# The first phase's loop rotated: four weighted score blocks at a trip's end, position picks behind them

## The chip, the core and the metric

The kernel runs on one core of a Trainium2 chip, as one program. The core's engines work from their own instruction streams and meet at semaphores: PE (matrix products), DVE (vector), ACT (scalar functions), POOL (GpSimd) and SP, which issues most DMAs. The metric is the time of one execution on the device in microseconds. Times of rows count from the start of the profiled execution's span.

## The reference

Two blocks of a gated cross-attention network run on 64 batches of 128 tokens with 128 features, each with a context of 120 rows; 16 heads of 64. The first block's attention is a cosine attention without a softmax, its feed-forward part a shared expert with the two best of eight experts by a sigmoid router. The second block's attention is a causal softmax attention, its feed-forward part a smaller router over eight experts.

```
x = x + tanh(g_xattn[0]) * cosine_attention(layernorm(x), ctx, ctx)   # ln, W_in, 16 heads, W_out
x = x + tanh(g_ffn[0])   * moe_top2_of_8(layernorm(x))                # shared expert + routed ones
x = x + tanh(g_xattn[1]) * softmax_attention(layernorm(x), ctx, ctx, mask, causal)
x = x + tanh(g_ffn[1])   * moe_grouped(layernorm(x))

attn  = (q @ k.T) / (|q| |k| + 1e-8);   out = attn @ v                # the cosine attention
probs = sigmoid(x @ Wr.T + rb);  scores, idx = top_k(probs, 2)        # the first router
out   = shared(x) + sum over the two experts of scores * expert(x)
```

## The kernel before, in words

The 64 batches are worked on in 16 groups of four (G = 16, NB = 4). The program is a list of sections; each is a list of stages, run once or as a hardware loop, and every engine has one function a stage (`t_` for PE, `v_` for DVE, `a_` for ACT, `p_` for POOL, `s_` for SP). The order of work on an engine is the order in which its functions stand in the section; nothing is planned at run time. `(stage, k)` in a list means the stage works on the group k after the trip's own. Results in PSUM pass through numbered jobs: a consumer waits on a count of `a_full`, `d_full` or `m_full`, a producer that needs the bank again on `a_done`, `d_done` or `m_done`.

The sections are these. OPEN (0 to 63 us) prepares group 0. ATTN0 is the first phase's loop of 15 trips (63 to 1101 us). A trip holds, in order: N (loads of the next group); L0B (attention of this group: 16 score blocks of four heads, each multiplied by 1 + tanh of its scale, written as `pT` by DVE, L1272; attention outputs and output projection; and, woven in, the layer norm of the next group's input, whose rstd POOL makes in `input_norms`, L767 to L778, and DVE applies at L1167); L0A (projections of the next group, values, squares for the norms); F0K (router and shared expert of this group, and the transposed keys of the next); Q (POOL's bias add to the next input, L809); F0Y (shared expert's down product, counts of rows for each expert, picks of the two positions and gates); W (POOL's eight indirect scatters of this group's rows to their experts' regions, L819 to L825).

ROUTED (1101 to 1176) does what is left of the last group, makes the table of expert blocks (RT), fills eight blocks behind the regions' ends with zeros (the zero pads, L625) and loads the first rows (XF). EXPERTS is a loop of six trips of 12 blocks of 256 rows (to 1386). TURN (to 1436) stores the last block (XL), loads positions, gates and the kept x of group 0 (H), gathers its two expert rows for each token and adds them (G: `gather` L852 to L855, `combine`), and makes queries, keys, values and the first four masked score blocks of the second phase (QA, QB). FIRST1 and ATTN1 (to 2520) are the second phase, CLOSE its last group.

Names that matter below: `prob` are the router's sigmoids; `rank` counts the experts that beat each; `sel` marks rank below 2; `hid` is the product of the shared expert's two halves; POOL's `scale_values` multiplies the next group's values by the key norms (L797), behind a wait for `sel`; `place` counts the steps of the picks; `held` is a copy that ends them; `places` (L1458 to L1466) works out where the rows of a group stand among the experts' outputs.

## Time and profile before

| what | value |
|---|---|
| time of the kernel, median of 3 runs | 2622.91 us (2621.18 to 2625.0) |
| the profiled execution's own time | 2615.97 us |
| its span | 2614.4 us |
| PE busy, mean granted clock | 2236.5 us (86%), 0.927 |
| DVE, ACT, POOL busy | 1737.4 (66%), 1539.8 (59%), 1172.3 us (45%) |
| first phase: OPEN, ATTN0, ROUTED | 0 to 1176 us |
| experts | 1176 to 1386.4 us |
| TURN, second phase | 1386.4 to 2614.4 us |

The span runs from the first to the last instruction of the profiled execution. The profiled execution lies 6.94 us below the median of the runs. The granted clock is the share of full speed at which PE was allowed to run, as a mean over its time. In the timelines "x4" gathers neighbouring instructions of one line into one row, the first number is the first one's start, the second their time together, and the bracket is the engine's idle time before them with what ended it. In a buffer's name several uses share one piece of memory, so some rows name another tenant.

### The profile page before, as it was taken

What the parts mean: (1) busy time and instruction counts of PE and PEld (TensorE: products, weight loads), DVE (VectorE), ACT (ScalarE), POOL (GpSimd) and SP (SyncE); (2) the same over time, 40 slices, a digit from 0 to 9 for tenths busy, and PEclk for the clock granted to TensorE, in tenths of its full rate; (3) what the DMA queues carried; (4) which work ended last, traced back from release to release, by engine and by line L of the source; (5) the groups of instructions that cost most, each with busy time, mean ns of one, the idle gap of its engine ahead of it and who ended that gap; (6) DMA issues with size and microseconds to landing.
All of it is one profiled execution on the core that took longest, in us unless ns stands there. A gap on an engine that the chain in (4) does not pass through costs nothing.

```text
span 2614.4 us, 59113 instructions
## 1 busy us (share of the span) xinstructions
PE 2236.5 (86%) x17770; PEld 1837.9 (70%) x17770; DVE 1737.4 (66%) x4077; ACT 1539.8 (59%) x4488; POOL 1172.3 (45%) x1375
## 2 busy tenths in 40 slices
PE   4688888888888888859995899999999999999996
PEld 2576676766677666738994777777777777777774
DVE  4567766677666777643333677787777777777873
ACT  4466666656666666613332767777666666677760
POOL 3244444444444444422223555555555555555541
PEclk9789989999988999979997999999999999999996
DMA  2643434443334433327873011111111111111121
GB/s 81 180 113 113 113 113 113 113 113 110 112 110 113 108 102 103 110 82 211 230 230 91 22 30 40 28 30 38 40 40 40 36 40 30 39 40 30 29 26 41
DMA packets 326350, 221.13 MB, mean 85 GB/s; under 512 B 31328, under 2 KB 303776, under 8 KB 326304
## 3 DMA queue, kind: packets, MB, share of 16 engines
q1 hardware_dynamic: 311936, 174.14, 24.3%
q0 software_dynamic: 14368, 46.42, 6.6%
q8 instruction: 23, 0.38, 0.1%
q14 instruction: 23, 0.19, 0.0%
HBM read 189.80 MB, written 34.22 MB: 86 GB/s over the span
## 4 chain that ended last, share of the span: by engine, by line
PE 35%; issue 30%; POOL 18%; DVE 9%; DMA 4%; ACT 1%; SPq 1%; POOLq 1%; DVEq 0%; ACTq 0%
POOL xs L822 5%; PE PD L1776 4%; PE PM L1785 4%; PE PA L1933 3%; POOL v_sb L797 3%; DMA ws<-cw_rows 3%; PE PD L2060 3%; POOL rst L761 2%; PE PA L2074 2%; PE PD L2074 2%; PE PD L1806 2%; DVE v_sb L1209 2%; POOL er L910 2%; PE PD L1700 2%; DVE xn_F L1167 1%
## 5 line engine op out<-in xcount | busy, mean ns | idle before, releaser
L910 POOL TENSOR_TENSOR er<-er,rrc 128x480 f32<-128x480 f32 x256 | 259.2, 1018 | 411.0 <-DVE rrc L1368 411.0
L1059 ACT ACTIVATE er<-er,nmx 128x120 f32<-128x120 f32 x1024 | 389.0, 384 | 58.0 <-DVE nmx L1325 57.3
L1011 ACT ACTIVATE er<-er,zk 120x128 f32<-120x128 f32 x1024 | 307.0, 387 | 145.9 <-DMA er<-scratch 145.5
L1776 PE MATMUL PD<-pT_hid,v_sb 120*64 120x128 f32 x3840 | 275.2, 290 | 58.6 <-DVE pT_hid L1272 42.5
L1776 PEld LDWEIGHTS PD<-pT_hid,v_sb 120*64 120x64 f32 x3840 | 218.8, 143 | 90.1 <-DVE pT_hid L1272 45.8
L797 POOL TENSOR_TENSOR v_sb<-v_sb,rkh 120x1024 f32<-120x1024 f32 x64 | 119.7, 1901 | 208.5 <-DVE sel L1512 199.1
L1059 ACT ACTIVATION_READ_ACCUMULATOR er<-er,nmx 128x1 f32 x1024 | 195.1, 191 | 0.0
L1272 DVE SCALAR_TENSOR_TENSOR pT_hid<-er,PD 120x512 f32<-120x512 f32 x256 | 163.3, 683 | 43.5 <-PE PD L1796 30.5
L1785 PE MATMUL PM<-wout_sb,oT 128*128 128x128 f32 x1024 | 153.3, 299 | 41.0 <-DVE oT L1281 40.6
L1304 DVE COPY v_sb<-PD 120x512 f32<-120x512 f32 x128 | 88.3, 692 | 134.5 <-PE PD L1704 132.8
L1321 DVE TENSOR_TENSOR er<-PD,mask_sum 128x480 f32<-128x480 f32 x256 | 164.4, 642 | 18.0 <-PE PD L1807 16.1
L1325 DVE TENSOR_REDUCE nmx<-er 128x4 f32<-128x480 f32 x256 | 167.2, 653 | 8.8
L1785 PEld LDWEIGHTS PM<-wout_sb,oT 128*128 128x128 f32 x1024 | 132.5, 204 | 57.1 <-DVE oT L1281 48.5
L1064 ACT ACTIVATE pT_hid<-PA 120x512 f32<-120x512 f32 x256 | 149.7, 586 | 38.7 <-PE PA L1933 37.3
L1806 PE MATMUL PD<-kT,qT 64*128 64x120 f32 x1024 | 151.3, 293 | 20.0 <-DVE oT L1363 18.4
L1806 PEld LDWEIGHTS PD<-kT,qT 64*128 64x128 f32 x1024 | 130.0, 197 | 51.6 <-issue 24.3
L1795 PE MATMUL PD<-qT,kT 64*120 64x128 f32 x1024 | 163.5, 310 | 0.7 <-ACT kT L989 0.7
L1796 PE MATMUL PD<-qT,kT 64*120 64x128 f32 x1024 | 163.5, 310 | 0.0
L1016 ACT ACTIVATE qT<-PA,bq_sb 128x512 f32<-128x512 f32 x128 | 88.1, 689 | 119.3 <-PE PA L1704 118.6
L1933 PE MATMUL PA<-ident,er 128*120 128x128 f32 x1024 | 157.5, 280 | 0.7 <-POOL er L910 0.7
L1795 PEld LDWEIGHTS PD<-qT,kT 64*120 64x120 f32 x1024 | 139.8, 207 | 19.9 <-issue 19.4
L1807 PE MATMUL PD<-kT,qT 64*128 64x120 f32 x1024 | 151.4, 293 | 0.0
(316 smaller groups left out, 6261.2 us busy)
## 6 DMA issues: line engine op xcount, KB each, us to landing
er<-scratch SPq DMA_DIRECT2D x256, 240.0 KB, 5.3
ab<-scratch SPq DMA_DIRECT2D x256, 128.0 KB
ws<-w_all POOLq DMA_DIRECT2D x74, 384.0 KB, 3.5
ws<-cw_rows SPq DMA_DIRECT2D x64, 256.0 KB, 5.0
xs_in<-xs SPq DMA_DIRECT2D x75, 128.0 KB, 3.4
ys<-ys_sb SPq DMA_DIRECT2D x74, 128.0 KB, 2.4
x_in<-x_kept SPq DMA_DIRECT2D x17, 256.0 KB, 2.6
x_in<-x SPq DMA_DIRECT2D x16, 256.0 KB, 3.1
```

The source lines that it names most:

```text
L797: pool.tensor_tensor(val, val, rkh[:, b * H:(b + 1) * H].unsqueeze(2).broadcast_to([SC, H, DH]), ALU.mult).then_inc(vs_ready, 1)
L910: pool.tensor_tensor(blk, blk, rrc[:, n % RING, :].unsqueeze(2).broadcast_to([128, HB, SC]), ALU.mult).then_inc(pnorm, 1)
L1011: last = nc.scalar.activation(row, row, ACT.Tanh, bias=zk[:, head:head + 1])
L1059: last = nc.scalar.activation(row, row, ACT.Exp, bias=nmx[:, n % RING, i:i + 1], scale=-1.0, accum_out=rsm[:, n % RING, i:i + 1])
L1321: nc.vector.tensor_tensor(blk, bank(at, job)[:, 0:HB * SC].rearrange("p (h k) -> p h k", h=HB), maskb[:, n * HB // H, :].unsqueeze(1).broa ...
L1325: nc.vector.tensor_reduce(nmx[:, n % RING, :], blk, AX_X, ALU.min).then_inc(rmax, 1)
L1776: last = pe.matmul(dst[64 * (i % 2):64 * (i % 2) + 64, (i // 2) * S:(i // 2 + 1) * S], v_sb[:, b, h * DH:(h + 1) * DH], pT[:, (2 * k + i % ...
L1785: last = pe.matmul(PM[:, b * D:(b + 1) * D], oT[:, k % 2, i, :], weights[:, 4 * half + i, :], start=(half == 0 and i == 0), stop=(half == ...
L1795: up = pe.matmul(even[0:SC, cols], kT[0:64, b, t, :], qT[0:64, t, b * S:(b + 1) * S], start=True, stop=True)
L1796: low = pe.matmul(odd[0:SC, cols], kT[64:128, b, t, :], qT[64:128, t, b * S:(b + 1) * S], start=True, stop=True)
L1806: up = pe.matmul(even[:, cols], qT[0:64, t, b * S:(b + 1) * S], kT[0:64, b, t, :], start=True, stop=True)
L1933: last = pe.transpose(dst[0:SC, i * S:(i + 1) * S], er[:, n % RING, i * SC:(i + 1) * SC], ident[:])
```

## The change

The loop of the first phase is rotated by a stage. LEAD, new, makes the first four score blocks of the next group at the end of a trip (PE's scores, ACT's tanh, DVE's `weighted`), and L0B begins at the fourth; the indices of its jobs move by `later`. The picks of positions leave F0Y for a stage P of their own, behind LEAD and ahead of W, and the `held` copy goes. The first router is cut in two: `prob` and the two comparisons, then the two `hid` products, then the rest to `sel`. The counts are made by two matmuls of 32 columns rather than 16 small ones, and DVE adds up the start rows of the four batches in three steps. The transposed keys of a batch wait for that batch's values rather than for all values. Four of the eight zero pads are issued by ACT. The loads of H for group 0, its `places`, and the loads of context and mask (now a stage L of their own) move to the end of ROUTED. TURN makes context, keys and values in KV, ahead of G, and x, queries and four score blocks in QS behind it; POOL gathers as the first step of its G. The second phase's stages keep their order. SP's stores of positions wait for P, as before for the picks. The core of the diff:

```diff
+LEAD = 4
...
 SECTIONS = [
-    (1, [("N", 0), ("L0A", 0), ("KT", 0), ("Q", 0)]),
-    (G - 1, [("N", 1), ("L0B", 0), ("L0A", 1), ("F0K", 0), ("Q", 1), ("F0Y", 0), ("W", 0)]),
-    (1, [("L0B", G - 1), ("F0", G - 1), ("F0Y", G - 1), ("W", G - 1), ("RT", 0), ("XF", 0)]),
+    (1, [("N", 0), ("L0A", 0), ("KT", 0), ("Q", 0), ("LEAD", 0)]),
+    (G - 1, [("N", 1), ("L0B", 0), ("L0A", 1), ("F0K", 0), ("Q", 1), ("F0Y", 0), ("LEAD", 1), ("P", 0), ("W", 0)]),
+    (1, [("L0B", G - 1), ("F0", G - 1), ("F0Y", G - 1), ("P", G - 1), ("W", G - 1), ("RT", 0), ("XF", 0), ("H", 0), ("L", 0)]),
     (X_TRIPS, [("X", 0)]),
-    (1, [("XL", 0), ("H", 0), ("G", 0), ("H", 1), ("QA", 0), ("QB", 0)]),
-    (1, [("G", 1), ("H", 2), ("CF", 0)]),
-    (G - 2, [("G", 2), ("H", 3), ("C", 1)]),
+    (1, [("XL", 0), ("KV", 0), ("G", 0), ("H", 1), ("QS", 0)]),
+    (1, [("G", 1), ("L", 1), ("H", 2), ("CF", 0)]),
+    (G - 2, [("G", 2), ("L", 2), ("H", 3), ("C", 1)]),
     (1, [("CL", G - 1), ("FX", G - 1)]),
 ]
...
+def later(job):
+
+    return job - LEAD
...
                 sp.wait_ge(table_ready, at("table", 17))
                 sp.wait_ge(moved, 1 + G)
-                for e in range(E):
+                for e in range(E // 2):
                     end = sp.value_load(ends[0:1, e:e + 1], min_val=0, max_val=ROWS - XB)
                     sp.dma_start(xs[bass.ds(end, XB), :].rearrange("(r p) d -> p r d", r=2), zero_rows).then_inc(padded, 16)
...
-            def s_g(g, at):
-
-                if at.section != TURN:
+            def s_l(g, at):
+
+                if at.section != ROUTED:
                     sp.wait_ge(mask_ready, at("mask"))
                     sp.wait_ge(a_done, at("a_done"))
                 sp.dma_start(c_raw[:], c_g[g]).then_inc(craw_loaded, 16)
...
             def p_h(g, at):
                 if at.section == TURN:
-                    if at.so_far("comb") == 0:
-                        pool.wait_ge(ys_last, 32)
-                        for k in range(X_RING):
-                            pool.wait_ge(ys_stored[k], 16 + 16 * XN // X_RING)
                     gather(at)
 
             def p_g(g, at):
                 if at.section == TURN:
+                    pool.wait_ge(ys_last, 32)
+                    for k in range(X_RING):
+                        pool.wait_ge(ys_stored[k], 16 + 16 * XN // X_RING)
+                    gather(At(ROUTED, len(SECTIONS[ROUTED][1]) - 2, 0))
                     for step in range(4):
                         combine(at, step)
                     p_ln(at, 7)
...
+            def a_lead(g, at):
+                act.wait_ge(nrm, at("nrm"))
+                tanh_blocks(at, range(LEAD))
+
             def a_l0b(g, at):
-                act.wait_ge(nrm, at("nrm"))
-                for n in range(BLK):
+                tanh_blocks(at, range(LEAD, BLK))
+
+            def tanh_blocks(at, blocks):
+
+                for n in blocks:
...
+            def a_kv(g, at):
+                inputs(at, 1, a_job(at, "C"))
+                for m in range(MT):
+                    keys1(at, m)
+
+            def a_qs(g, at):
+                inputs(at, 0, a_job(at, "X"))
+                for m in range(MT):
+                    queries(at, m)
...
+            def a_rt(g, at):
+
+                act.wait_ge(table_ready, at("table", 17))
+                act.wait_ge(moved, 1 + G)
+                for e in range(E // 2, E):
+                    end = act.value_load(ends[0:1, e:e + 1], min_val=0, max_val=ROWS - XB)
+                    act.dma_start(xs[bass.ds(end, XB), :].rearrange("(r p) d -> p r d", r=2),
+                                  zeros[:].unsqueeze(1).broadcast_to([128, 2, D])).then_inc(padded, 16)
...
+            def weighted(at, s, job, n):
+
+                dve.wait_ge(tanh_ready, at("tanh", n + 1))
+                nc.vector.scalar_tensor_tensor(pT[:, s % P_RING, :, :].rearrange("p h q -> p (h q)"),
+                                               er[0:SC, s % RING, :], 1.0, bank(at, job)[0:SC, :],
+                                               ALU.add, ALU.mult).then_inc(d_done, 1)
+
+            def v_lead(g, at):
+                dve.wait_ge(scaled, 3)
+                for s in range(LEAD):
+                    weighted(at, s, s_job(s), s)
...
+            def v_kv(g, at):
+                lower_c(at, a_job(at, "C"))
                 masks(at)
-                for j in range(QM - 2):
-                    values1(at, j, v1_job(j))
+                for j in range(2 * NB):
+                    values1(at, j, d_job(at, "V", j))
+
+            def v_qs(g, at):
+                lower_x(at, a_job(at, "X"))
+                dve.wait_ge(mask_ready, at("mask"))
+                for n in range(EARLY):
+                    masked_scores(at, n, d_job(at, "S", n))
...
             def v_h(g, at):
-                if at.section == TURN:
+                if at.section in (ROUTED, TURN):
                     places(at)
...
-            def router0(at):
-
+            def router0(at, part):
+
+                if part == 1:
+                    ranks(route, "route", at, 1, prob, before, E, cmp_a[:], cmp_b[:], (1, 2))
+                    nc.vector.tensor_scalar(flat(sel), flat(rank), 2.0, None, ALU.is_lt).then_inc(route, 1)
+                    return
 
                 dve.wait_ge(gate_ready, at("gate", 1))
                 nc.vector.tensor_scalar(prob[:], gth[:], 0.5, 0.5, ALU.mult, ALU.add).then_inc(route, 1)
                 dve.wait_ge(route, at("route", 1))
-                ranks(route, "route", at, 1, prob, before, E, cmp_a[:], cmp_b[:])
-                nc.vector.tensor_scalar(flat(sel), flat(rank), 2.0, None, ALU.is_lt).then_inc(route, 1)
+                ranks(route, "route", at, 1, prob, before, E, cmp_a[:], cmp_b[:], (0,))
...
-                router0(at)
+                router0(at, 0)
                 for half in range(2):
                     dve.wait_ge(a_done, at("a_done", g0_job(at, half) + 1))
                     nc.vector.tensor_tensor(hid[:, 0, half, :], bank(at, half), sg[:, half, :], ALU.mult).then_inc(d_done, 1)
+                router0(at, 1)
...
             def v_f0y(g, at):
                 dve.wait_ge(kept, at("kept", 16))
                 nc.vector.tensor_tensor(x2[:], bank(at, 0).rearrange("p (b d) -> p b d", b=NB), x1[:], ALU.add).then_inc(d_done, 1)
 
-                counts = bank(at, 1)
-                nc.vector.tensor_tensor(spot[:], counts[:, 0:NB * E].rearrange("p (b e) -> p b e", b=NB),
-                                        start_row[:].unsqueeze(1).broadcast_to([128, NB, E]), ALU.add).then_inc(place, 1)
-                dve.wait_ge(place, at("place", 1))
-                nc.vector.tensor_tensor(start_row[:], start_row[:], counts[:, NB * E:NB * E + E], ALU.add).then_inc(d_done, 1)
+                of_batch = bank(at, 1)[:, NB * E:2 * NB * E].rearrange("p (b e) -> p b e", b=NB)
+                for b in range(1, NB):
+                    if b > 1:
+                        dve.wait_ge(place, at("place", b - 1))
+                    nc.vector.tensor_tensor(base_row[:, b, :], base_row[:, b - 1, :], of_batch[:, b - 1, :], ALU.add).then_inc(place, 1)
+                dve.wait_ge(place, at("place", NB - 1))
+                nc.vector.tensor_tensor(spot[:], bank(at, 1)[:, 0:NB * E].rearrange("p (b e) -> p b e", b=NB), base_row[:],
+                                        ALU.add).then_inc(place, 1)
+                dve.wait_ge(place, at("place", NB))
+                nc.vector.tensor_tensor(start_row, base_row[:, NB - 1, :], of_batch[:, NB - 1, :], ALU.add).then_inc(d_done, 1)
+
+            def v_p(g, at):
+                dve.wait_ge(d_done, at.latest("F0Y")("d_done", 2))
                 for k in range(2):
                     nc.vector.scalar_tensor_tensor(pick[:, k, :, :].rearrange("p b e -> p (b e)"), flat(rank), float(k), flat(spot),
                                                    ALU.is_equal, ALU.mult).then_inc(place, 1)
                     nc.vector.scalar_tensor_tensor(pick[:, 2 + k, :, :].rearrange("p b e -> p (b e)"), flat(rank), float(k), flat(prob),
                                                    ALU.is_equal, ALU.mult).then_inc(place, 1)
-                dve.wait_ge(place, at("place", 5))
+                dve.wait_ge(place, at("place", 4))
                 nc.vector.tensor_reduce(picked[:].rearrange("p k b -> p (k b)"), pick[:].rearrange("p k b e -> p (k b) e"),
                                         AX_X, ALU.add).then_inc(place, 1)
-                dve.wait_ge(place, at("place", 6))
+                dve.wait_ge(place, at("place", 5))
                 nc.vector.tensor_copy(pos[:].rearrange("p (k b) -> p k b", k=2), picked[:, 0:2, :]).then_inc(place, 1)
                 nc.vector.tensor_scalar(sc[:], picked[:, 2:4, :], gates[:, 2:3], None, ALU.mult).then_inc(place, 1)
-                dve.wait_ge(d_done, at("d_done", 2))
-                nc.vector.tensor_copy(held[:], start_row[:, 0:1]).then_inc(place, 1)
...
             def turn_keys(at, job, j):
 
                 b, t0 = j // 2, 4 * (j % 2)
+                pe.wait_ge(d_done, at.latest("L0A")("d_done", 2 * b + 2))
                 dst = a_bank(at, job)
                 for i in range(4):
                     last = pe.transpose(dst[:, i * SC:(i + 1) * SC], v_sb[:, b, (t0 + i) * 128:(t0 + i + 1) * 128],
@@ -1741,7 +1785,6 @@
                 last.then_inc(a_full, 1)
 
             def t_kt(g, at):
-                pe.wait_ge(d_done, at("d_done"))
...
+            def t_lead(g, at):
+                pe.wait_ge(scaled, 3)
+                pe.wait_ge(a_done, at("a_done"))
+                for s in range(0, LEAD, 2):
+                    key_scores(s // 2, d_bank(at, s_job(s)), d_bank(at, s_job(s + 1)))
+
             def t_l0b(g, at):
-                pe.wait_ge(scaled, 3)
-                for s in range(BLK + 4):
-                    if s < BLK and s % 2 == 0:
-                        if s == 0:
-                            pe.wait_ge(a_done, at("a_done"))
-                        key_scores(s // 2, d_bank(at, s_job(s)), d_bank(at, s_job(s + 1)))
+                for s in range(LEAD - 1, BLK + 4):
+                    if LEAD <= s < BLK and s % 2 == 0:
+                        key_scores(s // 2, d_bank(at, later(s_job(s))), d_bank(at, later(s_job(s + 1))))
...
+            def t_kv(g, at):
                 pe.wait_ge(craw_loaded, at("craw_in"))
+                turn_tiles(at, a_job(at, "C"), c_raw, SC, SC)
+                for m in range(MT):
+                    project_keys(at, m, at("hi", 1) if m == 0 else None, at("lo", 1))
+                    values(at, d_job(at, "V", m), (wv_hi, wv_lo), m)
+
+            def t_qs(g, at):
                 pe.wait_ge(xn2_ready, at("xn2"))
-                turn_tiles(at, 0, xn["L1"], 128, S)
-                turn_tiles(at, 1, c_raw, SC, SC)
-                project_in(at, range(QM))
-
-            def t_qb(g, at):
-                project_in(at, range(QM, MT))
-                for j in (2 * NB - 2, 2 * NB - 1):
-                    values(at, v1_job(j), (wv_hi, wv_lo), j)
-                even, odd = d_bank(at, s1_job(2)), d_bank(at, s1_job(3))
-                pe.wait_ge(a_done, at("a_done", A_JOBS["QB"]))
-                query_scores(1, even, odd)
-
-            def project_pair(at, m, job, lo):
+                turn_tiles(at, a_job(at, "X"), xn["L1"], 128, S)
+                for m in range(MT):
+                    project_queries(at, m, at("hi", 1) if m == 0 else None, at("lo", 1))
+                for k in range(EARLY // 2):
+                    even, odd = d_bank(at, d_job(at, "S", 2 * k)), d_bank(at, d_job(at, "S", 2 * k + 1))
+                    pe.wait_ge(a_done, at("a_done", a_job(at, "Q", 4 * k + 3) + 1))
+                    query_scores(k, even, odd)
...
                 flat_sel = sel[:].rearrange("p b e -> p (b e)")
-                pe.matmul(dst[:, 0:NB * E], earlier[:], flat_sel, start=True, stop=False, skip_group_check=True)
-                for d in range(1, NB):
-                    pe.matmul(dst[:, d * E:NB * E], ones[:], flat_sel[:, 0:(NB - d) * E], start=False, stop=(d == NB - 1),
-                              skip_group_check=True)
-                for b in range(NB):
-                    last = pe.matmul(dst[:, NB * E:NB * E + E], ones[:], flat_sel[:, b * E:(b + 1) * E], start=(b == 0),
-                                     stop=(b == NB - 1), skip_group_check=True)
-                last.then_inc(d_full, 1)
+                pe.matmul(dst[:, 0:NB * E], earlier[:], flat_sel, start=True, stop=True)
+                pe.matmul(dst[:, NB * E:2 * NB * E], ones[:], flat_sel, start=True, stop=True).then_inc(d_full, 1)
```

## Rows read from the trace of the kernel before

**Rows 1.** Busy time by stretch: the first-phase loop (start:end, length, busy, clock).

```profile
155.10:1101.10 946.00, 804.39 (x6734) 645.48 (x6734) 665.25 (x1542) 582.93 (x1375) 424.48 (x476) 0.91 0.40 110
```

**Rows 2.** Waits: engine, line, releaser: us in total, times, longest.

```profile
POOL passed L825 <- DMA xs<-xn_F,pos: 62.7, 16, 5.0
...
DVE xn_L0A L1167 <- POOL rst L778: 14.2, 13, 2.4
```

**Rows 3.** POOL timeline, one trip: start, length, engine, line, operation, [idle before].

```profile
671.12 2.04 POOL L789 TENSOR_TENSOR pT_hid<-qT 128x512 f32<-128x512 f32 x2 [2.66 <-ACT qT L980]
686.55 7.48 POOL L797 TENSOR_TENSOR v_sb<-v_sb,rkh 120x1024 f32<-120x1024 f32 x4 [13.39 <-DVE sel L1512]
693.99 1.27 POOL L809 TENSOR_TENSOR x<-x_in,bias_sb 128x512 f32<-128x512 f32 x1
696.31 0.19 POOL L819 TENSOR_TENSOR passed<-zeros 128x1 f32<-128x1 f32 x1 [1.05 <-DVE held L1589]
...
710.67 0.19 POOL L825 TENSOR_TENSOR passed<-zeros 128x1 f32<-128x1 f32 x1 [4.11 <-DMA xs<-xn_F,pos]
...
714.31 0.20 POOL L778 TENSOR_TENSOR rst<-rst 128x4 f32<-128x4 f32 x1
```

**Rows 4.** DVE timeline, the same trip.

```profile
683.75 0.17 DVE L1509 TENSOR_SCALAR prob<-gth 128x32 f32<-128x32 f32 x1
...
686.31 1.29 DVE L1566 TENSOR_TENSOR pT_hid<-PD,oT 128x512 f32<-128x512 f32 x2
...
694.00 1.30 DVE L1580 SCALAR_TENSOR_TENSOR pick<-rank,prob 128x32 f32<-128x32 f32 x1
695.23 0.18 DVE L1578 SCALAR_TENSOR_TENSOR pick<-rank,spot 128x32 f32<-128x32 f32 x1
...
696.08 0.14 DVE L1589 COPY held<-start_row 128x1 f32<-128x1 f32 x1
696.53 2.48 DVE L1272 SCALAR_TENSOR_TENSOR pT_hid<-er,PD 120x512 f32<-120x512 f32 x4 [0.30 <-issue]
...
714.55 1.11 DVE L1167 TENSOR_SCALAR xn_L0A<-x_in,mv,rst 128x128 f32<-128x128 f32 x4 [0.75 <-POOL rst L778]
```

**Rows 5.** ACT timeline, the same trip: tanh of the score scales.

```profile
689.04 9.45 ACT L1011 ACTIVATE er<-er,zk 120x128 f32<-120x128 f32 x32 [1.43 <-DMA er<-scratch]
```

**Rows 6.** PE timeline, the same trip.

```profile
672.53 1.03 PE L1739 MATMUL PA<-ident,v_sb 120*128 120x120 f32 x8 [2.19 <-DVE v_sb L1209]
...
697.87 1.98 PE L1776 MATMUL PD<-pT_hid,v_sb 120*64 120x128 f32 x16 [3.04 <-DVE pT_hid L1272]
...
709.23 1.16 PE L1785 MATMUL PM<-wout_sb,oT 128*128 128x128 f32 x8 [1.29 <-DVE oT L1281]
710.32 1.09 PE L1776 MATMUL PD<-pT_hid,v_sb 120*64 120x128 f32 x16
```

**Rows 7.** Busy time and granted clock by stretch: head norms of two trips.

```profile
673.50:677.00 3.50, 3.50 (x18) 0.63 (x17) 2.06 (x3) 2.46 (x4) 0.00 (x0) 0.52 0.00 0
...
741.00:744.50 3.50, 3.01 (x25) 1.23 (x24) 2.34 (x4) 2.82 (x6) 0.00 (x0) 1.00 0.00 0
```

**Rows 8.** SP timeline, ROUTED: zero pads and row loads.

```profile
1162.66 8.44 SPq L625 DMA_DIRECT2D xs<-zeros  x8
1173.23 4.12 SPq L631 DMA_DIRECT2D xs_in<-xs  x4
```

**Rows 9.** SP, POOL, DVE, PE, ACT timelines, TURN.

```profile
1388.78 0.36 SPq L665 DMA_DIRECT2D posg<-pos_kept  x1
...
1393.76 0.18 POOL L852 TENSOR_TENSOR passed<-zeros 128x1 f32<-128x1 f32 x1 [9.69 <-DVE pos_y L1466]
...
1413.25 1.11 DVE L1167 TENSOR_SCALAR xn_L<-x,mv,rst 128x128 f32<-128x128 f32 x4 [1.44 <-POOL rst L761]
...
1414.47 1.09 PE L1677 MATMUL PA<-ident,xn_L 128*128 128x128 f32 x4 [28.63 <-issue]
...
1436.44 0.40 ACT L1059 ACTIVATE er<-er,nmx 128x120 f32<-128x120 f32 x1
```

159 lines of the change are left out of this document (70 added, 89 removed).

## Prediction

> **What bounds the kernel now.** I read the table of stretches first, then the waits, then the timelines of one trip. The first-phase loop (ATTN0), from its second trip on, runs 14 trips in 946.0 us, 67.57 us each, with PE busy 804 of 946 [rows 1]: no engine is full, so something makes the trip wait. The waits name it: DVE stands at the normalise of the next group's input, L1167, for POOL's last rstd step L778 in 13 trips, 14.2 us in all, 2.4 at most; POOL itself stands 62.7 us, about 4 a trip, for its own scatters to land [rows 2]. A wait that is short but there in nearly every trip says that the chain behind it sets the period.
>
> Followed back in the trip at 680 to 716 us, the chain is: DVE's `sel` (ready at 686.31), POOL's four value scalings from 686.55 for 7.48 us, its x+bias add (693.99 to 695.26), DVE's position picks, one of which stands 1.30 us beside POOL's add where the next takes 0.18 [rows 4], and the `held` copy, which ends the picks at 696.22 [rows 3, 4]; call that moment P. Then POOL's `passed` at 696.31, eight indirect scatters, the landing (`passed` again at 710.67, after 4.11 us idle), six small rstd steps that end at 714.51, and DVE's normalise at 714.55, 0.75 us late [rows 3, 4]. In all 15 trips P comes 0.87 to 1.07 us after the x+bias add and 9.8 to 10.0 after `sel`, whatever PE's clock was. From P to the end of rstd, R, it is 18.3 here (696.22 to 714.51), 18.4 in the mean; from R round to the next P 49.1, within a few tenths. 18.4 + 49.1 is the 67.5 of a trip. So a position pick that ends later costs its lateness in every trip, and work of the next group that starts earlier beside this chain buys nothing until DVE reaches the normalise, where it already waits.
>
> **The change part by part: the loop.** `sel` moves behind the two `hid` products, which took 1.29 us on DVE (686.31 to 687.60) [rows 4]; POOL waits for `sel` before its first scaling, so the whole chain goes back by +1.29. The products' input was there (no idle before them), and they start earlier; PE then starts the down product some 1.5 us earlier, and hence the residual add, but POOL's x+bias comes after the four scalings, not after the residual, so this is covered. From `prob` to P it was 12.37 us in the mean (683.75 to 696.22 here, 12.47) and becomes 13.66 by this alone.
>
> The counts go from 16 small matmuls to two, and DVE gets three chained additions. Both sit under POOL's 7.48 us of scaling, so the cost is nothing; without that cover the additions, at 0.2 each, would roughly cancel the shorter matmuls. The dropped `held` copy saves 0.14, which the picks' end takes over: with all picks behind the x+bias add I take P as its end + 0.92, as before. LEAD's four weighted blocks now stand ahead of the picks. Eight tanh blocks take 9.45 us from 689.04 [rows 5], so the fourth ends at 693.8, and its weighted block (four took 2.48, 0.62 each [rows 4]) at 694.5, which is 10.7 after `prob`; the x+bias add then ends 12.8 after `prob` (11.5 before). The picks so start at most 0.3 of their time late, bound 0 to +0.4; I take 0, since POOL's add still comes last. What waits behind the picks on DVE is then only L0B's product for `oT`; and on SP the two stores of positions and the next loads queue behind the end of P as before.
>
> Keys per pair: PE's first keys stood 2.19 us for the last copy of values [rows 6] although they need the first pair only; they now run inside that idle time, and cost nothing there. The head norms, at 673.50 behind those keys, then wait for POOL's last square alone, which ends at 673.16 [rows 3]: 0.34 at most, I take -0.25. In 10 of 15 trips the head norms ran at the lower clock, in this one at 0.52, in the next trip at 1.00 [rows 7], and there `prob` came about 0.5 us later; PE's gap is now cut in two by the keys, and I let half of these trips recover: 0.33 a trip in the mean, halved, -0.17 (bounds 0 and -0.33).
>
> Sum for a trip: 1.29 - 0.25 - 0.17 = **+0.87**, bounds +0.7 and +1.3; times 15 (14 trips and the first) **+13.0**, 10.5 to 19.5.
>
> **The change: ROUTED.** The last group has no next trip to wait for: its attention starts with four blocks done. They took 2.48 [rows 4], but the ab loads stand in SP's queue as before; I take -2.0 (-1 to -3.1). The shorter counts lie on the path there, -0.3. The eight zero pads held SP 8.44 us, 1.05 each, and X's row loads followed at 1173.23 [rows 8]; with half of them on ACT the last is issued 4.2 earlier, and the shared counter they wait for comes so much earlier: -4.4 with the one value load less between (0 to -5). H(0) and L(0), new at the end, put five loads on SP and four small operations on DVE ahead of X: hidden behind X's first loads, 0.6 at most. Sum **-6.7**, -2 to -9.
>
> Here the Trainium skill speaks against the change ("DMA: Bandwidth & Descriptors", Issuing engines are not separate DMA queues): all DMAs end on the same 16 DMA engines whoever issues them, and issuing on several saves the sequencer's time alone, "usually small relative to the DMA itself". By it the 4.4 would be 0 and the sum lower in gain by 4.4. The row shows issue time as the larger part here, eight issues in a row for 8.44 us, and I go by it.
>
> **The change: TURN.** Before, PE idled 28.63 us up to 1414.47 [rows 9], while POOL fetched expert rows for 10 us and combined them. POOL could not start the gather before DVE's places, made from loads that SP issued from 1388.78 on; `passed` came at 1393.76. With the places made in ROUTED it needs the experts' last rows stored alone, landed by 1388.75: -5.0, and the gather's ten us, the combine and the norm follow unchanged. After the normalise (1413.25 to 1414.36), the first exponential came at 1436.44 [rows 9], 22.07 later: x and context transposed, 24 key, 24 query and 24 value matmuls mixed. K, V, context and masks now run under the gather, where all engines are free; the rest is 1.1 of transposes, copies 1.2, 24 query matmuls at 0.4 to 0.2 us, copies, 4 blocks of scores, one mask, one maximum, the table load of 1.3: 12.2. That is -9.9. Sum **-14.8**, -11 (if V's copies or PE's clock after its new pause stand in the way) to -16. The second phase itself, 14 trips, keeps its order: 0.
>
> All: 13.0 - 6.7 - 14.8 = **-8.5**. On the profiled execution, 2615.97 for a span of 2614.4, this gives 2607.5; the median of the runs is 6.94 above that execution, so **2614.4**.
>
> **Rivals.** First, the other side: **PE's clock falls on the longer wait.** DVE waits at the normalise some 1.2 us more, `oT` waits behind it, and PE runs dry. Behind an idle of 3.04 us the attention product took 1.98 where it takes 1.09 otherwise, and behind 2.19 the granted clock was 0.52 [rows 6, 7], nearly all of it 1.2 GHz instead of 2.4. One such product and, by the same ratio, one projection of 1.16 would lose 0.89 + 0.94 = 1.8 a trip, 26 over 14 trips: 2640. It decides once PE's gap there reaches the 2.19 behind which the fall is seen. Against it: PE's gap in this stretch was 1.29 (for an `oT` that itself stood for its ab load), with 1.16 and 1.09 behind it at full speed [rows 6], and DVE's longer wait partly overlaps it. Second: **POOL's chain does not close the trip**, and the earlier blocks do. Attention's first product came at 697.87 after weighted blocks that began behind the picks at 696.53 [rows 4, 6]; with the fourth of them done at 694.5 it could start 3.4 us earlier, -48 over 14 trips, with -21.5 outside the loop: 2553, or 2566 if the 13.0 of the later `sel` count too. Against it: DVE's wait in 13 trips and the constant 49.1. Third: **the pads gain nothing**, as all eight end on the same engines: 4.4 lost, 2618.8. For it: the row loads start 2.1 us after the last issue (1171.10 to 1173.23), so landing counts too; against it: 8.44 us of issue [rows 8].
>
> **How the numbers follow.** My forecast has a chance of 0.50, and its own range is 2608 to 2629 (all the bounds of one side together: 10.5 - 9 - 16 = -14.5, and 19.5 - 2 - 11 = +6.5). The clock rival has 0.17, the chain rival 0.13, the pads 0.10, mixtures 0.10. 0.2% is 5.2 us, about what runs here can tell from no change: faster below 2617.7, slower above 2628.1. Of the forecast's 0.50, 0.33 lies under 2617.7 and 0.17 between; the chain rival is faster, the clock rival slower, the pads rival mostly the same (0.08, and 0.02 slower), mixtures 0.04, 0.03, 0.03: faster 0.50, same 0.28, slower 0.22. The range 2594 to 2642 takes in the clock rival and part of the mixtures, and leaves out the chain rival and a little of the high end.
>
> **What would show it.** In the changed kernel's loop: `hid` ahead of `sel`; POOL's first scaling 1.3 later after `prob`; four weighted blocks ahead of the picks; the picks ending 0.9 after the x+bias add; DVE's wait at L1167's counterpart grown from 1.0 to about 2 a trip; trips of 68.4. In ROUTED X's row loads four us nearer to the table. In TURN key and value products inside the gather, and the first exponential 35 us after the last expert store rather than 50. It would be wrong if trips shorten though the picks end later (then something else closed them), if the picks end before the x+bias add, or if PE's granted clock in the second half of L0B drops.

## The result: 0.26% slower, and the profile after

| | kernel before | changed kernel |
|---|---|---|
| median of 9 runs each | 2621.18 us (2616.69 to 2625.0) | 2629.23 us (2623.01 to 2632.24) |
| ratio of the runs, 95% interval | | 1.0026 [1.0015, 1.0038] |
| span of the profiled execution | 2614.4 us | 2621.8 us |

I had forecast 0.3% faster. The time lies in the range that I gave, on the side that I had given 0.22. By stretch, from landmarks in the two profiled executions (spans differ by +7.4). The picks end with `sc` here; the prediction took the `held` copy for the kernel before, which ends 0.07 later in the mean.

| stretch | predicted | measured |
|---|---|---|
| 14 trips of the loop, end of the picks to end of the picks | +12.2 | +23.7 (946.0 to 969.7) |
| ROUTED, attention and picks of the last group | -2.3 | -2.0 |
| ROUTED, end of the picks to the experts' first matmul | -4.4 | -0.3 |
| experts | 0 | +1.2 (the same code took 209.6 to 213.1 in the kernels below) |
| TURN, last expert matmul to first exponential | -14.8 | -14.5 (50.6 to 36.1) |
| second phase | 0 | -0.7 |

So TURN came out as worked out, and two steps did not: the loop, by 11.5 us, and the zero pads, by 4.1. ROUTED's first stretch agrees in its sum alone, as told below under why the prediction was wrong.

The stretches of the loop and of TURN (columns as in [rows 1]: PE, its weight loads, DVE, ACT, POOL, each with its number of instructions, then granted clock, DMA share and GB/s). In the loop PE is busy 10.6 us less than before, with 168 fewer matmuls, and yet the loop is longer.

```profile
155.30:1124.90 969.60, 793.80 (x6566) 632.93 (x6566) 658.69 (x1569) 584.94 (x1379) 424.76 (x476) 0.91 0.39 107
1408.60:1444.60 36.00, 22.93 (x112) 17.30 (x110) 12.76 (x33) 14.21 (x21) 22.65 (x25) 0.81 0.19 52
```

The trip that answers to the one shown before starts 11.5 us later. DVE, start and length of the operations that [rows 4] showed:

```profile
695.22 0.17 DVE L1546 TENSOR_SCALAR prob<-gth 128x32 f32<-128x32 f32 x1
...
696.10 1.28 DVE L1602 TENSOR_TENSOR pT_hid<-PD,oT 128x512 f32<-128x512 f32 x2
...
698.66 0.18 DVE L1542 TENSOR_SCALAR sel<-rank 128x32 f32<-128x32 f32 x1
...
701.91 0.69 DVE L1299 SCALAR_TENSOR_TENSOR pT_hid<-er,PD 120x512 f32<-120x512 f32 x1 [0.74 <-ACT er L1019]
...
705.41 0.69 DVE L1299 SCALAR_TENSOR_TENSOR pT_hid<-er,PD 120x512 f32<-120x512 f32 x1 [0.48 <-ACT er L1019]
...
708.47 0.22 DVE L1632 TENSOR_SCALAR sc<-picked,gates 128x8 f32<-128x8 f32 x1
...
721.11 0.69 DVE L1318 TENSOR_TENSOR oT<-PD,ab 128x512 f32<-128x512 f32 x1 [3.08 <-DMA ab<-scratch]
...
727.94 1.11 DVE L1189 TENSOR_SCALAR xn_L0A<-x_in,mv,rst 128x128 f32<-128x128 f32 x4
```

`hid` now stands ahead of `sel`, four weighted blocks (701.91 to 705.41) ahead of the picks, and `sc` ends them at 708.69, 13.47 after `prob` rather than 12.47 (to the end of `held`). Further down are the two rows that matter: an `oT` that stands 3.08 us for its ab load, and a normalise (727.94) with no wait for rstd. POOL, as in [rows 3]:

```profile
699.08 7.48 POOL L798 TENSOR_TENSOR v_sb<-v_sb,rkh 120x1024 f32<-120x1024 f32 x4 [14.00 <-DVE sel L1542]
706.52 1.26 POOL L810 TENSOR_TENSOR x<-x_in,bias_sb 128x512 f32<-128x512 f32 x1
708.77 0.19 POOL L820 TENSOR_TENSOR passed<-zeros 128x1 f32<-128x1 f32 x1 [0.99 <-DVE sc L1632]
...
726.96 0.20 POOL L779 TENSOR_TENSOR rst<-rst 128x4 f32<-128x4 f32 x1
```

Its first scaling comes 3.86 after `prob` (2.80 before), the scatters start at once behind the picks, rstd ends at 727.16. From the picks to rstd it is 18.47 (18.29 before). But the normalise comes 0.78 behind it, and the waits of the whole execution say that DVE now stands for another thing (the first row is the kernel before's):

```profile
DVE oT L1281 <- DMA ab<-scratch: 30.9, 30, 3.5
...
DVE oT L1318 <- DMA ab<-scratch: 60.6, 34, 3.5
...
DVE xn_L0A L1189 <- POOL rst L779: 4.4, 3, 2.4
```

DVE stands for rstd 3 times, not 13 [rows 2]. One of these, the longest with 2.4 us, lies in OPEN in both kernels, so in the loop it is 2 trips and 2.0 us where it was 12 trips and 11.8. It stands for ab loads (the second factor of `oT`, loaded from scratch) 60.6 us in all, where it was 30.9. PE, in the same trip:

```profile
703.82 1.09 PE L1819 MATMUL PD<-pT_hid,v_sb 120*64 120x128 f32 x16 [1.45 <-DVE pT_hid L1299]
...
721.86 2.08 PE L1828 MATMUL PM<-wout_sb,oT 128*128 128x128 f32 x8 [3.04 <-DVE oT L1318]
723.86 1.77 PE L1819 MATMUL PD<-pT_hid,v_sb 120*64 120x128 f32 x16
```

The first attention product comes at 703.82, five us ahead of the end of the picks (it came 1.65 behind them, [rows 6]). The projection that stands for the late `oT` had a gap of 1.29 in front of it before and ran in 1.16 [rows 6]; now the gap is 3.04, and it takes 2.08, the product behind it 1.77. That is the lower clock: the granted clock (the last column but two) was 0.66 of full speed in this stretch, where it had been 1.00 before (709.2 to 711.4 us).

```profile
721.00:726.00 5.00, 4.14 (x32) 3.75 (x34) 2.20 (x4) 4.15 (x15) 2.16 (x7) 0.66 0.86 239
```

It is so in most trips. Over the last 14, the gap before this third projection went from 0.78 to 2.76 in the mean, and the projection took more than 1.6 us in 10 trips, where it had in one; the `oT` that it waits for came 12.3 behind the picks in both kernels. SP tells why the load is late; first the kernel before, then the changed one:

```profile
701.54 2.21 SPq L598 DMA_DIRECT2D ab<-scratch  x2
...
709.34 0.37 SPq L618 DMA_DIRECT2D pos_kept<-picked  x1
...
714.00 2.83 SPq L599 DMA_DIRECT2D ab<-scratch  x2
```

SP stood for the picks to store positions (709.34), then issued the next input, four score scales, and from 714.00 the two ab transfers, where POOL's scatters are under way. That is 5.3 us behind the end of the picks in both kernels: the load's place in time hangs on the picks as it did before, and PE only arrives there earlier.

TURN as predicted (POOL, DVE, ACT):

```profile
1411.55 0.25 POOL L853 TENSOR_TENSOR passed<-zeros 128x1 f32<-128x1 f32 x1 [4.76 <-DMA ys<-ys_sb]
1411.95 1.03 POOL L856 DMA_INDIRECT ab<-ys,pos_y  x1 [0.15 <-issue]
...
1430.86 1.11 DVE L1189 TENSOR_SCALAR xn_L<-x,mv,rst 128x128 f32<-128x128 f32 x4 [1.44 <-POOL rst L762]
...
1444.63 0.40 ACT L1071 ACTIVATE er<-er,nmx 128x120 f32<-128x120 f32 x1 [0.54 <-DVE nmx L1358]
```

The gather starts 3.4 us after the last expert matmul (8.7 before) and the first exponential 12.7 after the normalise (22.07 before, [rows 9]).

### The profile page after: what moved, and what is told of

It reads as the page before. It is cut to its first block, busy times and chain, and to the rows that moved or that the text cites. A ratio compares the mean times of both kernels' runs of the same rounds, so it can differ in the third digit from the quotient of the medians.

```text
span 2621.8 us, 58817 instructions
## 1 busy us (share of the span) xinstructions
PE 2213.2 (84%) x17578; PEld 1812.0 (69%) x17578; DVE 1730.8 (66%) x4109; ACT 1541.7 (59%) x4488; POOL 1172.5 (45%) x1375
## 4 chain that ended last, share of the span: by engine, by line
PE 31%; issue 29%; POOL 19%; DVE 9%; ACT 5%; DMA 4%; SPq 1%; POOLq 1%; DVEq 0%; ACTq 0%
POOL xs L823 5%; PE PD L1819 4%; PE PM L1828 4%; POOL v_sb L798 3%; PE PA L1980 3%; POOL rst L762 2%; PE PD L2100 2%; PE PA L2114 2%; PE PD L2114 2%; DMA ws<-cw_rows 2%; PE PD L1849 2%; POOL er L911 2%; PE PD L1743 2%; DVE nw L1234 2%; DVE v_sb L1239 1%
## 5 line engine op out<-in xcount | busy, mean ns | idle before, releaser
L1819 PE MATMUL PD<-pT_hid,v_sb 120*64 120x128 f32 x3840 | 288.7, 299 | 47.9 <-DVE pT_hid L1299 29.8
L1819 PEld LDWEIGHTS PD<-pT_hid,v_sb 120*64 120x64 f32 x3840 | 229.1, 148 | 80.5 <-DVE pT_hid L1299 31.8
L1828 PE MATMUL PM<-wout_sb,oT 128*128 128x128 f32 x1024 | 161.8, 309 | 110.7 <-DVE oT L1318 110.4
L1828 PEld LDWEIGHTS PM<-wout_sb,oT 128*128 128x128 f32 x1024 | 139.2, 212 | 128.7 <-DVE oT L1318 118.2
L1838 PE MATMUL PD<-qT,kT 64*120 64x128 f32 x1024 | 171.6, 316 | 4.6 <-DVE base_row L1618 3.5
L1839 PE MATMUL PD<-qT,kT 64*120 64x128 f32 x1024 | 171.6, 316 | 0.0
L1318 DVE TENSOR_TENSOR oT<-PD,ab 128x512 f32<-128x512 f32 x128 | 87.7, 685 | 118.7 <-DMA ab<-scratch 60.6
L1849 PE MATMUL PD<-kT,qT 64*128 64x120 f32 x1024 | 146.8, 287 | 22.7 <-DVE oT L1396 18.9
```

Source lines behind the costliest of these rows:

```text
L1819: last = pe.matmul(dst[64 * (i % 2):64 * (i % 2) + 64, (i // 2) * S:(i // 2 + 1) * S], v_sb[:, b, h * DH:(h + 1) * DH], pT[:, (2 * k + i % ...
L1828: last = pe.matmul(PM[:, b * D:(b + 1) * D], oT[:, k % 2, i, :], weights[:, 4 * half + i, :], start=(half == 0 and i == 0), stop=(half == ...
L1838: up = pe.matmul(even[0:SC, cols], kT[0:64, b, t, :], qT[0:64, t, b * S:(b + 1) * S], start=True, stop=True)
L1839: low = pe.matmul(odd[0:SC, cols], kT[64:128, b, t, :], qT[64:128, t, b * S:(b + 1) * S], start=True, stop=True)
L1849: up = pe.matmul(even[:, cols], qT[0:64, t, b * S:(b + 1) * S], kT[0:64, b, t, :], start=True, stop=True)
```

## The experiments

Each was run in 5 rounds against the kernel before, and the ratio is to that kernel. How far two kernels lie apart is taken from their ratios (the changed kernel's is 1.0026), at 26 us for 1%; by the intervals that is good to some 4 to 7 us. A trip is given as the mean of 13; two executions of the same loop differ by some 0.3 in it (the changed kernel 69.3, the pads' kernel 69.6).

**`sel` ahead of `hid`.**

```diff
                 router0(at, 0)
+                router0(at, 1)
                 for half in range(2):
...
-                router0(at, 1)
```

> The changed kernel with the first router whole again: sel ahead of the two hid products. Theory A (the picks end 1.10 us later after prob because sel stands behind hid, and the rest of the trip hangs on the end of the picks): prob to the end of the picks falls from 13.48 to 12.4 us, a trip from 69.3 to 68.2, and 15 trips give 16 us back, from 2629 to about 2613. Rival B (since the normalise no longer waits for rstd in 11 of 14 trips, the attention closes the trip and not the picks): the picks end 1.1 earlier, but the normalise comes that much later after them, and the time stays within 3 us of 2629.

2616.55 us, ratio 0.9987 [0.9975, 0.9999], so 10 us (0.39%) under the changed kernel; a trip 68.2. The direction and place are A's, the size is smaller: the picks end 12.89 after `prob` in the mean, not 12.4. In 11 of 15 trips it is 12.5 to 12.7, in four 13.7 to 13.9, and DVE shows one of these.

```profile
699.02 2.48 DVE L1299 SCALAR_TENSOR_TENSOR pT_hid<-er,PD 120x512 f32<-120x512 f32 x4 [0.85 <-PE PD L1839]
701.42 0.18 DVE L1623 SCALAR_TENSOR_TENSOR pick<-rank,spot 128x32 f32<-128x32 f32 x1
...
702.34 0.22 DVE L1632 TENSOR_SCALAR sc<-picked,gates 128x8 f32<-128x8 f32 x1
```

With `sel` early POOL's add is done (at 700.21, 11.5 after `prob`) before LEAD's four blocks are, which start at 699.02 behind PE's scores and run to 701.50; the picks are then quick, 0.18 each, but stand behind the blocks (13.85 after `prob` in this trip). Against the 12.38 of the kernel before, the blocks make the picks 0.5 late in the mean as soon as the later `sel` no longer covers it; I had bounded that by 0.4.

**No blocks in LEAD.**

```diff
-LEAD = 4
+LEAD = 0
-                for s in range(LEAD - 1, BLK + 4):
+                for s in range(max(LEAD - 1, 0), BLK + 4):
```

> The changed kernel with no blocks in LEAD: all 16 weighted score blocks are made in L0B behind the picks, as before; the rest of the change stays. Theory A (the early blocks let PE reach the third projection sooner, it then idles 3 us for the ab load and goes on at half clock, which makes the normalise 0.84 us later after the picks): the gap before the third projection falls back to some 1.3 us, its 2.08 us to 1.16, the normalise follows rstd at once, and 14 trips give 12 us back; the last group loses its 2 us: about 2619. Rival B (the 0.84 is from the split router or the later picks themselves): no change in the loop, and 2 us slower, 2631. By my prediction the early blocks are worth nothing in the loop: also 2631.

2611.86, ratio 0.9960 [0.9945, 0.9975]: 17 us under the changed kernel, more than A's 10; a trip 68.3. PE before the third projection, and DVE's wait for rstd:

```profile
715.30 1.16 PE L1828 MATMUL PM<-wout_sb,oT 128*128 128x128 f32 x8 [0.60 <-DVE oT L1318]
```

```profile
DVE xn_L0A L1189 <- POOL rst L779: 14.7, 15, 2.4
```

The gap is 0.60, the projection 1.16 in all of the last 14 trips, and the normalise is back at rstd + 0.04 in all of them (the 15th wait is OPEN's). The early blocks cost the loop time. Some of the gain lies elsewhere than A said: the picks end 13.28 after `prob` and not 13.48.

**Eight pads on SP.**

```diff
-                for e in range(E // 2):
+                for e in range(E):
...
-            def a_rt(g, at):
...
```

> The changed kernel with all eight zero pads issued by SP again. Theory A (the pads' landing is set by the DMA engines, which in the changed kernel are busy 0.9 and more from 1187 to 1193 us, so that issuing them in half the time buys nothing): the first row load comes 23 to 25 us after the end of the picks as now, and the time stays within 1 us of the changed kernel's. Rival B, my prediction's step (issue sets it): 4.4 us slower.

2625.53, ratio 1.0023 [1.0009, 1.0037], against 1.0026 of the changed kernel: no loss. SP with all eight:

```profile
1192.70 8.46 SPq L626 DMA_DIRECT2D xs<-zeros  x8
1203.76 2.70 SPq L632 DMA_DIRECT2D xs_in<-xs  x3
```

and the changed kernel, with four on SP and four on ACT:

```profile
1184.44 4.24 SPq L626 DMA_DIRECT2D xs<-zeros  x4
1194.86 0.40 SPq L632 DMA_DIRECT2D xs_in<-xs  x1
...
1184.36 4.34 ACTq L1125 DMA_DIRECT2D xs<-zeros  x4
```

```profile
xs<-zeros ACTq DMA_DIRECT2D x4, 128.0 KB, 4.4
xs<-zeros SPq DMA_DIRECT2D x4, 128.0 KB, 5.0
```

Issued in 8.46 us the first row load follows 2.6 behind; issued in 4.3 us it follows 6.2 behind. Each pad took 3.1 us to land with all on SP, 4.4 and 5.0 when two engines issue (last column: median from issue to landing). In the changed kernel the 16 DMA engines were busy 0.98 of the time between 1187.5 and 1193 us. From the end of the last picks to the landing of the last pad it is 24.5 in the kernel before, 24.3 in the changed one, 25.0 here; to the first row load 25.2, 25.0 and 25.7.

**PE kept busy ahead of the late `oT`.**

```diff
+                        if k == 2 and at.section == ATTN0:
+                            spare = d_bank(at, later(av_job(k + 1)), later(s_job(2 * k + 3)) + 1)
+                            for _ in range(12):
+                                pe.matmul(spare, win_hi[:, 0:128], xT[:], start=True, stop=True)
                         pe.wait_ge(d_done, at("d_done", later(av_job(k)) + 1))
                         project_out(k, wout_sb)
```

> The changed kernel with 12 additional matmuls of 512 columns (some 2.8 us at full clock) on PE ahead of its wait for the third attention output in each trip of the loop; what they write is overwritten by the next attention product, so no result changes. No transfer and no DVE, ACT or POOL work is touched. Theory A (the clock behind the idle costs the time): the third projection takes 1.16 again rather than 2.08 and the product behind it 1.09, the normalise follows rstd at once, and 14 trips give about 12 us back, to 2617. Rival B (the late ab load itself sets the normalise, and the clock is a by-product): within 3 us of 2629, or slower by what the additional matmuls delay.

2618.30, ratio 0.9987 [0.9977, 0.9997]: 10 us under the changed kernel, with twelve more matmuls in each trip and nothing else changed.

```profile
716.92 3.06 PE L1871 MATMUL PD<-xT,win_hi 128*128 128x512 f32 x12
720.49 1.16 PE L1828 MATMUL PM<-wout_sb,oT 128*128 128x128 f32 x8 [0.51 <-DVE oT L1318]
721.58 1.09 PE L1819 MATMUL PD<-pT_hid,v_sb 120*64 120x128 f32 x16
```

```profile
DVE xn_L0A L1189 <- POOL rst L779: 16.0, 14, 2.4
```

`oT` comes as late as it did (12.48 behind the picks, 12.21 without the filling), the projection behind it takes 1.16 and the product 1.09 at a granted clock of 1.00, and DVE stands for rstd again, in 13 trips of the loop. So it is the clock behind the gap that costs the time, and not the late load itself.

**Stores of positions on POOL, so that SP is not held by the picks.**

```diff
             def s_w(g, at):
                 sp.wait_ge(d_done, at.latest("F0Y")("d_done", 1))
                 sp.dma_start(x2_kept[g], x2[:]).then_inc(kept, 16)
-                sp.wait_ge(place, at("place"))
-                sp.dma_start(sc_kept[g], sc[:]).then_inc(kept, 16)
-                sp.dma_start(pos_kept[g], picked[:, 0:2, :].rearrange("p k b -> p (k b)")).then_inc(kept, 16)
...
                                                 xn["F0"][:, b, :], None).then_inc(sent, 16)
+                pool.dma_start(sc_kept[g], sc[:]).then_inc(sent, 16)
+                pool.dma_start(pos_kept[g], picked[:, 0:2, :].rearrange("p k b -> p (k b)")).then_inc(sent, 16)
```

> The changed kernel with the two stores of gates and positions issued by POOL behind its eight scatters, on the scatters' own semaphore, so that SP no longer stands for the end of the picks before it issues the next input, score scales and ab loads. Theory A (the third ab load is late because it stands on SP behind that wait): the load is issued some 4 us earlier, the third attention output comes about 9 to 10 us after the end of the picks rather than 12.2, PE's idle time before the third projection goes from 3.0 to below 1.5, it takes 1.16 again, and the normalise follows rstd at once (18.6 us): 0.84 a trip, 12 us in all, to about 2617 (rstd is still 18.6 behind the picks, so no more). Rival B (the DMA engines, busy with the scatters, set when ab lands): issue earlier, landing as late, time within 3 us of 2629.

2660.26, ratio 1.0153 [1.0135, 1.0171]: 33 us slower than the changed kernel. Both theories missed. The first half is as A says: the third `oT` comes 10.0 behind the picks, the gap is 0.79 and the projection 1.16. But the next wait takes more than that. PE, then DVE:

```profile
736.89 1.16 PE L1827 MATMUL PM<-wout_sb,oT 128*128 128x128 f32 x8 [0.79 <-DVE oT L1317]
...
747.20 2.08 PE L1827 MATMUL PM<-wout_sb,oT 128*128 128x128 f32 x8 [3.88 <-DVE oT L1317]
749.21 1.98 PE L1818 MATMUL PD<-pT_hid,v_sb 120*64 120x128 f32 x16
```

```profile
745.44 1.11 DVE L1188 TENSOR_SCALAR xn_L0A<-x_in,mv,rst 128x128 f32<-128x128 f32 x4 [3.98 <-POOL rst L776]
```

The attention now reaches the normalise some 4 us ahead of rstd, which is itself 1.06 later in the mean with the two stores on POOL (0.7 without one trip of 23.8, in which the landing came late). DVE stands there 55.0 us in 14 trips of the loop, the fifth `oT` behind it, PE idles 3.88 and goes on at half clock (0.50 granted from 747.2 to 751.2). This is the first rival of my prediction, at the place I had named, brought about by relieving another wait.

**The same with PE kept busy there** (16 matmuls, `k == 4` rather than `k == 2`).

> The kernel of e5 (gates and positions stored by POOL) with 16 additional matmuls of 512 columns, some 3.7 us at full clock, on PE ahead of its wait for the fifth attention output, which in e5 stands for the normalise; what they write is overwritten, no transfer is touched. Theory A (e5 is slow because PE idles 3.9 us while DVE stands for rstd, and goes on at half clock): the fifth projection takes 1.16 rather than 2.08 and the next product 1.09 rather than 1.98, which is 1.8 a trip, 25 us, to about 2635. Rival B (e5 is slow because rstd itself comes 1.1 us later and the rest of the attention then waits on DVE): within 5 us of 2660.

2637.61, ratio 1.0065 [1.0048, 1.0082]: 23 us less than without the filling; a trip 69.7 rather than 71.5, the 1.8 that A gave. The other 10 us above the changed kernel stay.

```profile
732.14 3.99 PE L1870 MATMUL PD<-xT,win_hi 128*128 128x512 f32 x16
735.97 1.06 PE L1827 MATMUL PM<-wout_sb,oT 128*128 128x128 f32 x8
736.95 1.09 PE L1818 MATMUL PD<-pT_hid,v_sb 120*64 120x128 f32 x16
```

**rstd ahead of the landing, in the kernel before.** POOL's wait for its scatters and `passed` (L824, L825) move from W into the next trip's L0B, behind `input_norms`.

```diff
             def p_l0b(g, at):
                 if at.section == ATTN0:
                     input_norms(at.before())
+                landed(at("sent", 16))
                 p_ln(at, 5)
```

> The kernel before with one edit: POOL makes the rstd of the next input ahead of its wait for the scatters' landing instead of behind it. Theory A (in the kernel before, sel, POOL's chain and the landing close the trip): rstd ends some 14 to 15 us behind the picks rather than 18.6, DVE no longer stands at the normalise (14.2 us in 13 trips), a trip falls by 1.0 from 67.7 and the time by 13 to 15, to about 2607. Rival B (that wait was only the visible end of something else that closes the trip): the time stays within 4 us of the kernel before.

2607.81, ratio 0.9952 [0.9934, 0.9969]; as A has it.

```profile
690.24 0.19 POOL L826 TENSOR_TENSOR passed<-zeros 128x1 f32<-128x1 f32 x1 [1.05 <-DVE held L1596]
...
703.87 0.20 POOL L780 TENSOR_TENSOR rst<-rst 128x4 f32<-128x4 f32 x1
...
705.28 0.20 POOL L821 TENSOR_TENSOR passed<-zeros 128x1 f32<-128x1 f32 x1
```

```profile
DVE xn_L0A L1174 <- POOL rst L780: 2.4, 1, 2.4
```

rstd ends 13.8 behind the first `passed`, the landing is looked at after it (705.28), and DVE does not stand for rstd in the loop (the one wait is OPEN's). The loop's part in the profiled execution is smaller than the ratio, though: 940.4 rather than 946.0, 0.40 a trip and not the 1.0 that A gave, since the attention itself gets to the normalise at 18.18 in the mean. The other half of the gain in that execution lies before the loop's first picks and in the second phase. The edit does not touch the latter, and it took 1173.8 to 1177.9 us in the executions of all these kernels; so this half may be chance, and what it is stays open.

**The same edit in the changed kernel.**

> The changed kernel with the same single edit. Theory A (in the changed kernel the attention, late by the ab load and the lower clock, reaches the normalise behind rstd in 11 of 14 trips, so that rstd no longer closes the trip): only the 4.4 us that DVE still stood there in 3 trips can come back, 2625, some 9 us less gain than the same edit gives the kernel before. Rival B (rstd closes this trip too): 13 us or more, 2616 or below.

2627.31, ratio 1.0028 [1.0018, 1.0038]: nothing, beside 0.48% in the kernel before. rstd no longer closed the changed kernel's trip. With rstd early in both, the normalise shows when the attention gets there by itself: 18.18 behind the picks in the kernel before, 19.84 in the changed one, so that the change made it some 1.7 later.

**Combinations.**

> The changed kernel with no blocks in LEAD and with sel ahead of hid: of the loop's change only the keys per pair and the two counts are left. Theory A (the costs of the two edits add): prob to the end of the picks 12.2 to 12.4, rstd 18.6 behind it, a trip at 67.3, which is 1.0 less than without LEAD alone: 14 us below that kernel, near 2598. Rival B (they overlap): no lower than 2608.

2596.61, ratio 0.9911 [0.9895, 0.9926], a trip 67.2: the two costs add, as A has it (30 us under the changed kernel, 17 and 10 singly).

> The changed kernel with no blocks in LEAD, sel ahead of hid, and rstd ahead of the landing; the stores stay on SP. Theory A: the third ab load comes late as in the kernel before but DVE does not stand for rstd, so the normalise comes 17.5 us behind the picks rather than 18.5: a trip at 66.2, 14 us below e7, near 2583. Rival B (moving the stores is what e8 gained by): near 2595.

2586.83, ratio 0.9865 [0.9847, 0.9883], a trip 66.6: nearer to A. The normalise comes 17.6 behind the picks, so it was the early blocks that made the attention late. The early rstd alone gains 12 us here, where with the early blocks and the late `sel` it gained nothing.

> The changed kernel with three edits together: sel ahead of hid, the stores of gates and positions on POOL, and POOL's rstd of the next input ahead of its wait for the scatters' landing instead of behind it. Theory A (the loop is closed by sel, POOL's chain and the landing; the early blocks pay once that chain is short): rstd ends some 15 us behind the picks rather than 18.6, the normalise comes with it, and a trip falls by 0.6 to 1.1 (sel) + 0.84 (clock) + 3 to 3.6 (landing), from 69.3 to about 64.5: some 70 us less than the changed kernel, near 2560. Rival B (ACT's tanh or the output loads stand right behind that chain): a gain of 1 to 2 us a trip over the sel edit alone, near 2595.

2575.20, ratio 0.9827 [0.9805, 0.9850], the lowest of all and 52 us under the changed kernel; a trip 65.9, between the theories. POOL and DVE:

```profile
678.37 0.19 POOL L824 TENSOR_TENSOR passed<-zeros 128x1 f32<-128x1 f32 x1 [2.50 <-DVE sc L1638]
...
693.20 0.20 POOL L778 TENSOR_TENSOR rst<-rst 128x4 f32<-128x4 f32 x1
```

```profile
686.97 0.69 DVE L1324 TENSOR_TENSOR oT<-PD,ab 128x512 f32<-128x512 f32 x1 [1.82 <-DMA ab<-scratch]
...
693.76 1.11 DVE L1195 TENSOR_SCALAR xn_L0A<-x_in,mv,rst 128x128 f32<-128x128 f32 x4
```

rstd is ready 15.0 behind `passed`, and the normalise comes 0.4 behind it here, 0.9 in the mean: in most trips the attention is now what arrives last. In each of the four kernels that store from POOL, the twelfth of the last 14 trips took 72 to 75 us, with the landing late; the cause of that stays open.

> The same three edits as in e6 but with no blocks in LEAD. Tells what the early blocks are worth once neither POOL's chain nor SP's queue stands in their way. Theory A (the early blocks are then worth the time by which the attention starts earlier): the normalise is reached by DVE some 17 to 18 us behind the picks instead of 15, a trip at about 66.3, 25 us slower than e6. Rival B (they are worth nothing even then): within 5 us of e6.

2578.28, ratio 0.9845 [0.9828, 0.9863], a trip 66.0. B: within 5 us of the kernel with LEAD, and the intervals overlap. The four early blocks were not shown to be worth anything, even with POOL's chain and SP's queue out of their way.

## Why the prediction was wrong, step by step

**`sel` and the picks: right.** I gave +1.29 from `prob` to the end of the picks; it was +1.10 (12.38 to 13.48 in the mean of 13 trips, the picks 0.91 behind POOL's add as I took them). My 12.37 was the mean to the end of `sc`; to `held`, as I had defined P, it is 12.45. Putting `sel` back gives 10 us.

**Keys per pair: right in the sum, by luck.** -0.25 and -0.17 predicted, -0.36 measured from the last square to `prob`: 10.14 in nearly all trips, where two thirds had 10.6. The other third had 10.14 before, too, so the earlier keys themselves gave nothing, where I had -0.25; all of it is the clock of the head norms, full in 14 of 15 trips where I had let half recover.

**The early blocks at nothing in the loop: the step that failed.** I wrote that work of the next group that starts earlier "buys nothing until DVE reaches the normalise, where it already waits". That it buys nothing was right. That it costs nothing was wrong. From the end of the picks to the normalise it was 18.58 and is 19.41: +0.83 a trip, 11.6 us over 14, which is the size of the miss in the loop. Sum: 1.10 - 0.36 + 0.83 = 1.57 a trip, with 1.69 measured over the 14; the 0.12 left lies between the normalise and the last square. I had the clock rival, with 1.8 a trip, but put it behind the normalise and argued against it that PE's gap in this stretch was 1.29 because `oT` stands for its ab load. I took the gap as fixed. A gap between an early engine and a late transfer is the difference of two times: the load hung on the picks and stayed, PE's work before it moved forward, and so the gap grew to 3.04. The filling (10 us) and the kernel without early blocks (17 us) show this from both sides. My price was near, though at the wrong place: the attention by itself got some 1.7 later. It cost 0.83 and not 1.8 because DVE had stood for rstd by some 0.8 a trip (11.8 us over 14), and that wait took the first part. The time lies well inside my range because I had let the range take in the clock rival; of the forecast's own it stands at the very end (2629).

**rstd as what closes the trip: right for the kernel before, with little behind it.** The edit that only moves rstd gained there and gained nothing in the changed kernel. But I read the wait too high: OPEN's 2.4 us is in my 14.2 us and 13 trips. And of the 0.8 a trip that DVE stood in the loop, 0.4 came back in the profiled loop.

**The pads: wrong, 4.4 to 0.** I took the issue time as the price because eight issues filled 8.44 us. Halving it left the row loads where they were, since each pad then took longer to land: the last one at 24.3 behind the picks, 24.5 before. This was my third rival. The rule of the Trainium skill that I weighed against the row ("DMA: Bandwidth & Descriptors", Issuing engines are not separate DMA queues) held: these runs agree with it.

**TURN: right**, -14.5 for -14.8, and in its parts: -5.1 to the normalise (-5.0), -9.4 behind it (-9.9).

**ROUTED's first stretch: the sum by luck**, -2.0 for -2.3. Up to `prob`, where I had -2.0 for the four blocks, it was -0.5; from `prob` to the picks, where I had -0.3, it was -1.5, and the granted clock in the shared expert's products there had been 0.57 before and was 0.74. The whole stretch, 46.9 before and 44.9 in the changed kernel, took 46.8 and 47.3 with the same code in the kernels with the filling and with all pads on SP, so that a gain here is not shown.

**The ranges: narrower than their own terms.** The loop's upper bound of +1.3 a trip left out the +0.4 that I had allowed for late picks, and ROUTED's terms reach from -0.7 to -8.4 and not from -2 to -9.

## What to carry to other kernels

When work is moved ahead of a wait that stays, price the wait as it will be: the gap grows by what was moved, and here PE's next products ran at half clock behind most of the longer gaps. A wait for something that is not needed yet (here rstd behind a landing, `sel` behind `hid`, SP behind the picks) was worth more here than an earlier start of the work behind it; but try such edits together too, since moving SP's stores alone made the next wait the worse one (+33 us), and all three gave -52 us. Where an idle stretch can't be closed, matmuls that nobody reads kept the clock up and saved 10 and 23 us.

## What the runs showed of the hardware

PE's clock fell from 2.4 to 1.2 GHz behind gaps of 3.04 and 3.88 us; with 12 and 16 matmuls of 512 columns in them (3.06 and 3.99 us) the next projections took 1.16 and 1.06 rather than 2.08. I had not expected that additional matmuls could make the kernel faster. The length of the last gap alone does not tell: in the loop of the changed kernel one third projection took 1.66 us behind 3.02, another 1.20 behind 2.39, and in the kernel before one took 2.08 behind 2.30. Eight transfers of 128 KB were through 24.3 us after the picks when two queues issued them in 4.3 us, and 24.5 to 25.0 after when one issued them in 8.4, beside three weight loads of 384 KB.
